# Graph spreads with rows as two fp32r parts and counts widened to fp32r

### Which function is being tuned?

```python
def gcn_conv(x, W, b, src, dst, n):            # N = 3125, 128 features, 50000 edges
    loop = jnp.arange(n)
    s, d = jnp.concatenate([src, loop]), jnp.concatenate([dst, loop])
    deg = jax.ops.segment_sum(jnp.ones_like(d), d, num_segments=n)
    dinv = jnp.where(deg > 0, deg ** -0.5, 0.0)
    h = x @ W
    msg = h[s] * (dinv[s] * dinv[d])[:, None]
    return jax.ops.segment_sum(msg, d, num_segments=n) + b

x = x + gcn_conv(relu(gcn_conv(relu(layernorm(x)), W1, b1)), W2, b2)     # layer 0, and again as layer 3
...
```

### What was edited?

`g` is split into two fp32r parts, so that a matmul has 256 columns. The weights must then be fp32r as well: the counts are widened from bf16 into two new buffers `at_r`, 16 blocks (`FRONT`) and 9 blocks (`BACK`) of 128 columns a window. In the first spread VectorE does both; in the other three ScalarE does the front and VectorE the back. The weights of a matmul are now 128 columns wide, not 125.

```diff
-        parts = p.sb("parts", [R, W, 3, D], BF16)
-        rest = p.sb("rest", [R, W, D])
+        parts = p.sb("parts", [R, W, 2, D], F32R)
+        at_r = [p.sb(f"at_r{b}", [R, W, 128], F32R) for b in two]
...
+        FRONT, BACK = slice(0, 16), slice(16, W)
+        def widen(engine, chunks, c, m):
+            return engine(at_r[m % 2][:, chunks, :], at_sb[m][0:R, chunks, :])
...
                 link(nc.vector.tensor_copy(parts[:, s, 0, :], g[:, s, :]))
-                link(nc.vector.tensor_tensor(rest[:, s, :], g[:, s, :], parts[:, s, 0, :], ALU.subtract))
-                link(nc.vector.tensor_copy(parts[:, s, 1, :], rest[:, s, :]))
-                link(nc.vector.tensor_tensor(rest[:, s, :], rest[:, s, :], parts[:, s, 1, :], ALU.subtract))
-                nc.vector.tensor_copy(parts[:, s, 2, :], rest[:, s, :]).then_inc(split, 1)
+                nc.vector.tensor_tensor(parts[:, s, 1, :], g[:, s, :], parts[:, s, 0, :].bitcast(F32), ALU.subtract).then_inc(split, 1)
...
+            def widen_front(c, m, n):
+                at_least(dve, product, c - 1)
+                at_least(dve, copied, c * 4 + 2)
+                widen(nc.vector.tensor_copy, FRONT, c, m).then_inc(front_cast, 1)
+            def widen_back(c, m, n):
+                at_least(dve, product, c - 1)
+                if make:
+                    at_least(dve, copied, c * 4 + 4)
+                else:
+                    at_least(dve, a_in[m], n * 16 + 16)
+                widen(nc.vector.tensor_copy, BACK, c, m).then_inc(back_cast, 1)
...
-                nc.vector.tensor_reduce(total[b][:, :], ps[b][0:R, 0:3 * D].rearrange("p (c d) -> p d c", c=3), AX.X, ALU.add).then_inc(added, 1)
+                nc.vector.tensor_reduce(total[b][:, :], ps[b][0:R, 0:2 * D].rearrange("p (c d) -> p d c", c=2), AX.X, ALU.add).then_inc(added, 1)
...
-            pipeline(dve, W, [(0, window)])
+            pipeline(dve, W, [*([(1, widen_front)] if make else []), (1, widen_back), (0, window)])
...
-                    if make:
-                        at_least(pe, copied, c * 4 + (r + 1))
-                    elif r == 0:
-                        at_least(pe, a_in[m], n * 16 + 16)
+                    if r == 0:
+                        at_least(pe, front_cast, c + 1)
+                    if r == 2:
+                        at_least(pe, back_cast, c + 1)
...
-                        ins = nc.tensor.matmul(ps[b][0:R, 0:3 * D], at_sb[m][0:R, s, 0:R], parts[:, s, :, :].rearrange("p c d -> p (c d)"),
+                        ins = nc.tensor.matmul(ps[b][:, 0:2 * D], at_r[b][:, s, :], parts[:, s, :, :].rearrange("p c d -> p (c d)"),
...
+        else:
+            @block.scalar
+            def _(act):
+                def widen_front(c, m, n):
+                    at_least(act, a_in[m], n * 16 + 16)
+                    at_least(act, product, c - 1)
+                    widen(nc.scalar.copy, FRONT, c, m).then_inc(front_cast, 1)
+                pipeline(act, W, [(0, widen_front)])
+                act.wait_ge(front_cast, W)
```

More of the change, by code:

```diff
@@ L1154, in spread @@
             p.sem(n) for n in ("biased", "split", "product", "done", "chain", "added", "turned", "copied"))
+        front_cast, back_cast = p.sem("front_cast"), p.sem("back_cast")
         a_in = [p.sem(f"a_in{m}") for m in four]
```

### What did one profiled run look like?

The page is one execution under the profiler, slowest core; times in us unless marked ns, Lnnn a source line. Parts: engine busy times, 40 slices in busy tenths (PEclk is TensorE's granted clock), DMA queues, the critical chain, the costliest instruction groups (busy, mean ns, idle before and its releaser), DMA issues. The chain is left out here.

```text
span 3705.4 us, 94613 instructions
## 1 busy us (share of the span) xinstructions
PE 3177.4 (86%) x24240; PEld 2868.2 (77%) x24240; DVE 2359.1 (64%) x6776; ACT 1824.3 (49%) x4447; POOL 1391.6 (38%) x1398
## 2 busy tenths in 40 slices
PE   0627999949897999999799999979999993698987
PEld 0325777738674999999599999959999992697766
DVE  4765888852446666666566666656666666896453
ACT  1233555525305666666466666646666661574000
POOL 0001222200003777776277777627777761000000
PEclk9557999969998999999899999989999996899989
DMA  0003666638443777776377777637777771220534
GB/s 28 1 2 125 217 216 216 214 112 293 173 158 103 216 215 214 214 215 194 102 216 215 214 215 214 196 101 216 214 215 214 214 197 38 88 87 27 185 127 150
DMA packets 462665, 608.49 MB, mean 164 GB/s; under 512 B 52804, under 2 KB 402943, under 8 KB 462459
## 3 DMA queue, kind: packets, MB, share of 16 engines
q1 hardware_dynamic: 398712, 422.13, 36.8%
q0 software_dynamic: 60128, 164.13, 16.5%
q10 hardware_dynamic: 3744, 21.28, 1.4%
HBM read 503.18 MB, written 104.16 MB: 164 GB/s over the span
## 5 line engine op out<-in xcount | busy, mean ns | idle before, releaser
L1677 POOL DMA_INDIRECT l_msg_got<-send_rows,l_msg_idx x1248 | 1239.1, 993 | 525.0 <-issue 469.8
L1821 ACT ACTIVATE l_msg_hid_t<-l_msg_ps,l_b 128x256 f32<-128x256 f32 x1248 | 522.8, 469 | 608.5 <-PE l_msg_ps L1770 608.5
L1779 PE MATMUL l_msg_ps<-l_w,l_msg_hid_t 128*128 128x128 f32 x4992 | 658.3, 274 | 0.0
L1779 PEld LDWEIGHTS l_msg_ps<-l_w,l_msg_hid_t 128*128 128x128 f32 x4992 | 609.9, 191 | 0.0
L1764 PE MATMUL l_msg_ps<-l_msg_edge,l_we_h 128*128 128x256 f32 x2496 | 598.8, 302 | 0.0
L1718 DVE TENSOR_TENSOR l_agg<-l_agg,l_msg_ps_a 125x256 f32 x627 | 264.0, 421 | 308.9 <-issue 308.9
L1217 PE MATMUL l_spread_ps<-l_spread_parts,l_spread_at 125*125 125x384 bf16 x2500 | 433.3, 332 | 28.1 <-DMA l_spread_at<-a_cols 22.0
L1705 DVE TENSOR_TENSOR l_msg_msg_b<-l_msg_ps,l_b 128x256 f32<-128x256 f32 x624 | 264.9, 425 | 300.7 <-PE l_msg_ps L1779 299.7
L1764 PEld LDWEIGHTS l_msg_ps<-l_msg_edge,l_we_h 128*128 128x128 f32 x2496 | 429.4, 190 | 0.0
L1217 PEld LDWEIGHTS l_spread_ps<-l_spread_parts,l_spread_at 125*125 125x125 bf16 x2500 | 342.4, 140 | 96.5 <-DMA l_spread_at<-a_cols 22.6
L1758 PE MATMUL l_msg_ps<-ident,l_msg_got 128*128 128x128 f32 x2496 | 376.4, 274 | 38.9 <-DMA l_msg_got<-send_rows,l_msg_idx 38.8
(11 more groups left out here) (334 smaller groups left out, 4830.0 us busy)
## 6 DMA issues: line engine op xcount, KB each, us to landing
l_msg_edge<-edges SPq DMA_DIRECT2D x624, 256.0 KB
l_spread_at<-a_cols SPq DMA_DIRECT2D x75, 800.0 KB, 4.3
edges<-encode_both SPq DMA_DIRECT2D x100, 500.0 KB, 6.3
l_msg_rel_b<-rel_rows SPq DMA_DIRECT2D x624, 64.0 KB
encode_raw<-in_edge_attr SPq DMA_DIRECT2D x100, 250.0 KB
a_cols<-l_spread_at ACTq DMA_DIRECT2D x25, 800.0 KB
l_msg_got<-send_rows,l_msg_idx POOLq DMA_INDIRECT x1248
l_spread_a<-a_rows SPq DMA_DIRECT2D x25, 782.0 KB
```

The lines of the kernel that those rows point to most:

```text
L1677: pool.indirect_dma_start(got[m][:, h, :], None, p_dram, bass.IndirectOffsetOnAxis(ap=idx[m][:, h:h + 1], axis=0)).then_inc(gathered[m], 16)
L1779: ins = nc.tensor.matmul(ps2[q][:, h, 0:D], hid_t[q][:, c, h * 128:(h + 1) * 128], M.w2[:, c, :], start=(c == 0), stop=(c == 1))
L1821: ins = nc.scalar.activation(hid_t[q][:, c, :], ps1[q][:, c, :], ACT.Relu, bias=M.b1[:, c:c + 1])
```

### What were the times without the change?

| of the profiled execution | |
|---|---|
| its own time | 3707.1 us |
| its span | 3705.4 us |
| busy: TensorE, VectorE, ScalarE | 3177.4, 2359.1, 1824.3 us |
| L1217, matmuls of the four spreads | 2500, busy 433.3 us, 323/326/582 ns each (minimum, median, maximum) |
| L1217, weight loads | 2500, 132/137/230 ns each |
| idle time of TensorE before L1217 | 44.6 us on loads of the counts, 14.9 us on the split of the rows |
| loads of the counts in three spreads | 75 of 800 KB, 4.3 us (median) from issue to landing, 12.2 us at most |
| DMA, 985 to 1050 us (second spread) | 191 GB/s at a share of 0.54 |
| first spread, 830 to 972 us | TensorE busy 138.40 of 142 us |

### Did it help?

Run time went down by 2.8%.

The kernel after takes 3607.05 us (median; 3595.96 to 3608.38) against 3711.0 us before (four runs of each): a ratio of 0.9718, with a 95% interval of 0.97 to 0.9736. That is about 104 us less. The profiled execution after took 3606.25 us, with a span of 3604.4 us.

A forecast was written before the change was run, and what follows sets the result against it. TensorE was taken to set the pace in all four spreads before the change; 80 us from three spreads plus 17 us from the first gave 97 us, less a little for stalls: 3618 us, range 3588 to 3654 us.

The forecast's parts named there:

- Price of the new matmul: Spreads: an fp32r matmul of 256 columns takes 0.12 us, a window 3.0 us; three spreads gain 80 us.
- The widening fits under the matmuls: Spreads loading turned counts: ScalarE widens in about 2 us, VectorE in 0.78, some 2.6 in all, under 3.0 us.
- The loads keep up: Spreads loading turned counts: 800 KB every 3.0 us, 273 GB/s, at a share of about 0.77.
- What binds the first spread: First spread: VectorE and the chain turn, copy, widen bind, near 4.8 us a window, TensorE needing 4.4; gain about 17 us.
- The starts even out: Start of each spread: shorter split against a widening before the first matmul, counted as even.
- The feared slower end: All spreads: fp32r weights not hidden behind 256 columns, 0.20 us a matmul, 5.0 us a window, 3803 us; slower chance 0.04.

### Why was the prediction right, and where it was not?

The main cause is the number of columns. Before, TensorE set the pace of all four spreads with 2500 matmuls of 384 columns, one every 162.5 ns where turned counts are loaded; with 256 columns each is 53.3 ns shorter. With the columns alone taken away (two bf16 parts, nothing widened, so without the third part's precision) the windows after the first of each spread became 129.4 us shorter in all, and the kernel took 3567.3 us. fp32r gives 30.8 us of this back: 6.6 in each of the three loading spreads, at 10.9 ns a matmul, and 11.1 in the first. That leaves the 98.5 us by which the change shortened them. The other half is shown too: with fp32r, all the widening and 384 columns the kernel took 3739.9 us, against 3607.05 for the change and about 3711 before. The forecast was a gain of 97 us less a little, 3618 us; the gain was 104.

- *Price of the new matmul.* It was taken from fp32r matmuls of the same shape in the message stage, 0.12 us. Measured: 120.0 ns, 3.00 us a window. The forecast for the three spreads was 80 us; the three spreads became 27.1, 28.8 and 28.0 us shorter, 83.9 in all, 77.7 of them in the 24 windows after the first. Taking the price from a row with the same type and shape is what made this exact; scaling the old matmul by its columns would have given 108 ns, 2.7 us a window and a gain some 22 us too large over these three spreads.
- *The widening fits under the matmuls.* Forecast: 2 us on ScalarE, 0.78 us and about 2.6 us in all on VectorE. Measured: 1.90, 0.75, and a wait of 0.56 us in a window of 3.00, so 2.44. With the widening all but removed the window was still 3.00 us and the kernel took 3601.3 us, with an interval that overlaps with the change's. Once the windows follow each other, the widening costs nothing.
- *The loads keep up.* Forecast: 273 GB/s at a share of 0.77. Measured: 273 GB/s at 0.81, with no gap of TensorE in 45 us of windows. The share was scaled from a stretch that took in the spread's start (191 GB/s at 0.54); a steady one before, 205 GB/s at 0.60, scales to 0.80.
- *What binds the first spread: wrong.* The prediction put VectorE and the chain of turn, copy and widen there, near 4.8 us a window, with TensorE needing 4.4. TensorE binds: it was busy for all of 70 us, and when nearly all the widening was left out, so that VectorE's work there fell from 48.2 to 25.4 us, the window stayed at 4.65 us. VectorE widens the front in 1.23 us, not 1.4, and needs less than a window. TensorE's own need was put too low: every matmul was taken at 0.12 us, but the first fp32r matmul after turns takes 362 to 365 ns where the others take 278 to 283, and the second starts 201 to 205 ns after it. With two bf16 parts the first takes 272 to 275 ns, and a window is 4.14 us. The two errors nearly cancel, so this term came out close by luck: 17 us were forecast and 18.9 measured, 20.9 in the windows less 2.0 at the start.
- *The starts even out: nearly.* A widening now stands between the first load and the first matmul, but the split is shorter. Three starts became 1.7 to 2.5 us shorter, the first 2.0 longer: 4.2 us together. The balance hides larger terms. The four starts take 66.3 us before, 50.5 with two bf16 parts (the same short split, nothing widened) and 62.1 with the change, so that widening in fp32r costs 11.6 us there; with the split put back to its old length they grow by 15.1 us and the kernel takes 3628.6. The idle times of 44.6 and 14.9 us in the table of the time before add those of matmuls and weight loads; the matmuls alone waited 22.0 us for loads and 6.1 for the split, and with the change 28.6 for the widened front.
- *The feared slower end.* It was fp32r weights that do not hide behind 256 columns, 0.20 us a matmul everywhere; no row stood behind that price. That did not come: along a row fp32r costs 11 ns and not 80. But a distance of 0.20 us did come between the first two matmuls after turns, three times in each window of the first spread.

### What carries over to other kernels?

Where TensorE sets the pace of a row of accumulating matmuls, count its moving columns first: fewer parts of a wider type are worth the columns saved, less a fixed price per matmul (here 53.3 ns saved against 10.9). Take that price from a row of the same type and shape, which this profile already had in another stage, and with the same neighbours: in short rows between turns fp32r cost some 18.5 ns a matmul (11.1 us over 600 of them), because of the first of each row. A conversion that the new type needs costs nothing as long as the converting engines have idle time left in every window and TensorE has none, which the idle time before their instructions shows; at a stage's start, before anything overlaps, it is paid (here 11.6 us over four starts).

### What did the runs show of the hardware that was not expected?

Along a row of matmuls, the price of fp32r is a constant per matmul at the full clock, and is not seen at the half clock. In the first window of the third and fourth spreads, whose stretch has a granted clock of 0.5 (1.2 GHz) after TensorE had waited for its first weights, matmuls of 256 columns come, from the third on, every 213 to 214 ns in fp32r and in bf16 alike, and those of 384 columns every 320 ns in both; at 2.4 GHz the pairs are 120.0 against 109.1 and 173.3 against 162.5. That it is as large at 384 columns speaks against a weight load that sets the pace, which wider matmuls would hide better. What it is stays open. The Trainium skill, page "TensorE: Matmul & The Clock Gate", section "Back-to-back issue gap", gives N/2.4 + 2.5 ns for N columns at the full clock, as the gap of an isolated matmul, and says that in a stream of weight loads and matmuls it counts too much at large N. The estimates by the formula, 109.2 and 162.5 ns, agree with both bf16 paces, though here every matmul has its own weight load; fp32r departs from it by 10.8.

In the first spread, where rows of eight fp32r matmuls alternate with eight bf16 turns, the mean distance is 131.0 ns; with bf16 in the same place it is 109.5. The difference beyond 11 ns is at the head of each row: the first matmul takes some 82 ns longer than the others, and the second starts 201 to 205 ns after it. It is neither the widening (131.0 ns with nearly none) nor the width of the weights (130.0 ns at 125 columns). It fits a weight load that nothing hides: the fp32r loads take 187 to 202 ns there against 135 to 139 in bf16. At the half clock, where a row starts after a standstill, the distance between its first two matmuls follows the first load: loads of 289, 285, 180 and 105 ns (fp32r with weights of 128 and 125 columns, bf16 with 125 and 128) gave 378, 374, 266 and 188 ns in the third spread. No run tests that cause by itself.

Weights of 128 instead of 125 columns shorten a bf16 weight load from 137 to 98 ns (medians, two bf16 parts in both), and the kernel not at all: 109.1 ns a matmul, and 3568.0 us after 3567.3. The Trainium skill, page "TensorE: Matmul & The Clock Gate", section "Weight-path perf modes — Fast Weight Load (FWL) and DoubleRow", says that fast weight load is on when there are 128 weights and the type is not FP32; the trace agrees for bf16, and the fp32r loads, 186 ns at 125 and 192 at 128, show no such step.
